# Attention: the output projection spread over both pairs, query matmuls ahead of the first value matmul, row sums divided in SBUF, bias added by VectorE

### What does this kernel compute?

```python
# attention
q, k, v = x @ Wq, x @ Wk, x @ Wv                  # 16 heads of 64
w = softmax(q k^T / sqrt(64))
x = layernorm(x + (w v) @ Wo + bo)
# feed-forward: a shared expert, and the best 2 of 16 routed ones
shared = silu(x @ Sg) * (x @ Su) @ Sd
probs = softmax(x @ Wr);  topk_p, topk_i = top_k(probs, 2)
routed = sum over e of cw[:, e] * (silu(x @ Wg[e]) * (x @ Wu[e])) @ Wd[e]
x = layernorm(x + routed + shared)
```

### Which lines change?

- The output projection of one block of 128 queries is split: its first half of 512 columns is computed in the even pair, the second half in the odd one, in M, one matmul on every second step from step 14 on. It starts with pair 8; transposes and logits follow two pairs later, in V, in even pairs alone (four transposes on each of steps 9 and 11, four router matmuls on each of steps 17 and 19).
- Five of a pair's eight query matmuls stand ahead of its first value matmul, the others on steps 1, 3 and 5; the query norm moves from step 18 to step 13.
- The spread row sums go to a buffer of their own, `dn2`, and are inverted there in place; before, the reciprocal was written to M in PSUM, one half after the other. On VectorE the division now follows the query copy, the normalisation, the turned copy and the query maximum.
- The bias is loaded to 128 partitions and added by VectorE to the residual row; before, it was a ninth matmul of one row.
- Block 27 is normalised, turned and routed after the loop; four bias additions for the last blocks stand ahead of the last division. `sq` has one buffer for two, `aT` 15 slots for 14.
- The cast of the expert weights is issued in 48 parts of a third of an expert (pairs 4 to 51) for 32 of a half (pairs 4 to 35). The scratch for the descriptors of software DMA is set to 8192.
- SyncE loads the next residual row ahead of the store of the turned block; the waits for the stores of block 27 move behind later stores.

```diff
--- before.py
+++ after.py
@@ -30,7 +30,7 @@
 SLICES = [1, 2, 3, 4, 5, 6, 7, 0]
 ORDER_A = ["K0", "K1", "K2", "N0", "K3", "N1", "K4", "N2", "K5", "N3", "K6", "N4",
            "K7", "N5", "V0", "N6", "V1", "N7", "V2", "V3", "V4", "V5", "V6", "V7"]
-NAT = 14
+NAT = 15
 NSTG = 24
 TILES = [16 * s + r for r in range(16) for s in range(3) if 16 * s + r < NRT]
 VB = 16 * 65
@@ -61,7 +61,7 @@
 
 
 def write_program(known):
-    nc = bass.Bass("TRN2", target_bir_lowering=False)
+    nc = bass.Bass("TRN2", target_bir_lowering=False, dynamic_dma_scratch_size=8192)
 
     xti = nc.dram_tensor("xti", [128, NCH * T], F32, kind="ExternalInput").ap()
     xrow = nc.dram_tensor("xrow", [T, D], F32, kind="ExternalInput").ap()
@@ -119,12 +119,13 @@
         x1 = sbt("x1", [128, 1024], BF16, sa)
         x1t = sbt("x1t", [128, 1024], BF16, sa)
         lall = sbt("lall", [128, NB * NE], F32, sa)
-        sq = sbt("sq", [128, 2 * QT], BF16, sa)
+        sq = sbt("sq", [128, QT], BF16, sa)
+        qs = sbt("qs", [128, 3 * QT], BF16, sa)
         wb = sbt("wb", [128, 8192], BF16, sa)
         pt = sbt("pt", [128, 3 * E2], BF16, sa)
-        qs = sbt("qs", [128, 3 * QT], BF16, sa)
         astg = sbt("astg", [128, E2], F32, sa)
         bob = sbt("bob", [128, 1024], BF16, sa)
+        dn2 = sbt("dn2", [128, E2], F32, sa)
         sa.close()
 
 
@@ -157,6 +158,7 @@
         c2 = sbt("c2", [128, NB], F32, sc)
         sl1 = sbt("sl1", [128, NB], U32, sc)
         sl2 = sbt("sl2", [128, NB], U32, sc)
+        sbt("gap_d", [128, 512], BF16, sc)
         rc01 = sbt("rc01", [128, 2 * 1024], F32, sc)
         xrw = sbt("xrw", [128, 2 * 1024], BF16, sc)
         sbt("gap_e", [128, 2048], BF16, sc)
@@ -329,8 +331,7 @@
 
             def q_norm(n, b):
                 pe.wait_ge(*at("qsq", n))
-                pe.matmul(b, onesq[:, :], sq[:, (n % 2) * QT:(n % 2 + 1) * QT],
-                          start=True, stop=True).then_inc(*sig("qnm", n))
+                pe.matmul(b, onesq[:, :], sq[:, :], start=True, stop=True).then_inc(*sig("qnm", n))
 
             def scores(m):
                 n, j = divmod(m, NJ)
@@ -361,19 +362,15 @@
 
             def wo_mm(blk, hf, k, b):
                 t, b4 = divmod(blk, 4)
-                if k == 0:
-                    if hf == 0:
-                        pe.wait_ge(*at("aw", t * NP + 7))
-                    if blk == 0 and hf == 0:
-                        pe.wait_ge(*at("wo", 0))
-                        pe.wait_ge(*at("bo", 0))
-                if k < NP:
-                    a = aslot(t * NP + k) + b4 * 128
-                    pe.matmul(b, at_[:, a:a + 128], wb[:, k * 1024 + hf * QT:k * 1024 + (hf + 1) * QT],
-                              start=(k == 0), stop=False)
-                else:
-                    pe.matmul(b, onesq[0:1, :], bob[0:1, hf * QT:(hf + 1) * QT],
-                              start=False, stop=True).then_inc(*sig("womm", (blk, hf)))
+                if blk == 0 and hf == 0 and k == 0:
+                    pe.wait_ge(*at("wo", 0))
+                if b4 == 0 and hf == 0:
+                    pe.wait_ge(*at("aw", t * NP + k))
+                a = aslot(t * NP + k) + b4 * 128
+                mm = pe.matmul(b, at_[:, a:a + 128], wb[:, k * 1024 + hf * QT:k * 1024 + (hf + 1) * QT],
+                               start=(k == 0), stop=(k == NP - 1))
+                if k == NP - 1:
+                    mm.then_inc(*sig("womm", (blk, hf)))
 
             def turn(blk, c, src, b):
                 tr = pe.transpose(b.bitcast(BF16)[:, c * 128:(c + 1) * 128],
@@ -387,43 +384,49 @@
                 if c == NCH - 1:
                     mm.then_inc(*sig("rmm", blk))
 
+            def next_q(n, j):
+
+                n2 = n + 2
+                if n2 >= NN:
+                    return
+                if j == 0:
+                    claim("V")
+                    for kc in range(5):
+                        q_mm(n2, kc, V)
+                elif j in (1, 3, 5):
+                    q_mm(n2, 5 + j // 2, V)
+                    freed["V"] = ("qe", n2)
+
             def background(n, j):
 
-                t, p = divmod(n, NP)
-                n2 = n + 2
-                if n > 0 and j == 0:
-                    freed["M"] = ("aw", n - 1)
-                if n2 < NN and j < 8:
-                    if j == 0:
+
+                if j > 0:
+                    next_q(n, j)
+                blk = (n - 10) // 2
+                if n >= 10 and n % 2 == 0:
+                    if j == 9:
+                        pe.wait_ge(*at("x1n", blk))
                         claim("V")
-                    q_mm(n2, j, V)
-                    freed["V"] = ("qe", n2)
-                if n2 < NN and j == 18:
+                    if j in (9, 11):
+                        for c in range(4):
+                            turn(blk, 2 * (j - 9) + c, x1, V)
+                        freed["V"] = ("xtv", blk)
+                    if j == 17:
+                        claim("V")
+                    if j in (17, 19):
+                        for c in range(4):
+                            route_mm(blk, 2 * (j - 17) + c, x1t, V)
+                        freed["V"] = ("lgv", blk)
+                if n + 2 < NN and j == 13:
                     claim("V")
-                    q_norm(n2, V)
-                    freed["V"] = ("qmx", n2)
-                if t == 0:
-                    return
-                blk = (t - 1) * 4 + p // 2
-                if p % 2 == 0 and j >= 14:
-                    hf, k = divmod(j - 14, 9)
-                    if k == 0:
-                        claim("MV"[hf])
-                    wo_mm(blk, hf, k, (M, V)[hf])
-                    freed["MV"[hf]] = ("rad", (blk, hf))
-                if p % 2 == 1 and 15 <= j < 19:
-                    if j == 15:
-                        pe.wait_ge(*at("x1n", blk))
+                    q_norm(n + 2, V)
+                    freed["V"] = ("qmx", n + 2)
+                if n >= 8 and j >= 14 and j % 2 == 0 and j < 30:
+                    blk = (n - 8) // 2
+                    if j == 14:
                         claim("M")
-                    turn(blk, 2 * (j - 15), x1, M)
-                    turn(blk, 2 * (j - 15) + 1, x1, M)
-                    freed["M"] = ("xtv", blk)
-                if p % 2 == 1 and 22 <= j < 24:
-                    if j == 22:
-                        claim("M")
-                    for c in range(4 * (j - 22), 4 * (j - 22) + 4):
-                        route_mm(blk, c, x1t, M)
-                    freed["M"] = ("lgv", blk)
+                    wo_mm(blk, n % 2, (j - 14) // 2, M)
+                    freed["M"] = ("rad", (blk, n % 2))
 
             pe.wait_ge(*at("cst", "all"))
             pe.wait_ge(*at("ones", 0))
@@ -447,19 +450,28 @@
             for m in range(NM):
                 if m + 2 < NM:
                     scores(m + 2)
+                if m % NJ == 0:
+                    next_q(m // NJ, 0)
                 values(m)
                 background(*divmod(m, NJ))
 
 
             TB = [psS[0], psS[1], psMV, psA]
-            freed["M"] = ("aw", NN - 1)
+            pe.wait_ge(*at("x1n", 27))
+            claim("V")
+            for c in range(NCH):
+                turn(27, c, x1, V)
+            pe.wait_ge(*at("xtv", 27))
+            for c in range(NCH):
+                route_mm(27, c, x1t, V)
+            freed["V"] = ("lgv", 27)
             claim("M")
             claim("V")
             pe.wait_ge(*at("E", NM - 1))
             for b in range(4):
                 blk = 28 + b
                 for hf in range(2):
-                    for k in range(NP + 1):
+                    for k in range(NP):
                         wo_mm(blk, hf, k, TB[b][:, hf * QT:(hf + 1) * QT])
             for b in range(4):
                 blk = 28 + b
@@ -764,24 +776,26 @@
             def divide(n):
                 ve.wait_ge(*at("dbc", n))
                 for h in range(2):
-                    if h == 1:
-                        ve.wait_ge(*at("am", n))
-                    ve.reciprocal(M[0:64, :], astg[64:128, h * QT:(h + 1) * QT]).then_inc(*sig("rcp", (n, h)))
+                    d = dn2[0:64, h * QT:(h + 1) * QT]
+                    ve.reciprocal(d, d).then_inc(*sig("rcp", (n, h)))
                     ve.wait_ge(*at("rcp", (n, h)))
                     if h == 0 and n >= NAT:
                         ve.wait_ge(*at("womm", (((n - NAT) // NP) * 4 + 3, 1)))
                     a = aslot(n)
                     op = ve.tensor_tensor(at_[h * 64:(h + 1) * 64, a:a + QT], astg[0:64, h * QT:(h + 1) * QT],
-                                          M[0:64, :], ALU.mult)
-                    if h == 0:
-                        op.then_inc(*sig("am", n))
-                    else:
-                        op.then_inc(*sig("aw", n))
+                                          d, ALU.mult)
+                op.then_inc(*sig("aw", n))
+
+            def bias_rows(blk, r):
```

(83 more changed lines are left out.)

### Where does the old version spend its time?

How to read it: one execution, slowest core, us unless ns; L and a number is a source line. 1 busy time by engine, 2 the same in 40 slices (tenths; PEclk the granted TensorE clock), 3 DMA queues, 4 the chain that set the end, 5 groups by cost and what they waited for, 6 DMA issues and landing times.

```text
span 3813.6 us, 53245 instructions; the slowest of 8 cores (3721.3 to 3813.6 us)
## 1 busy us (share of the span) xinstructions
PE 3369.0 (88%) x17216; PEld 1364.0 (36%) x17216; DVE 1223.3 (32%) x1387; ACT 2408.2 (63%) x2399; POOL 500.1 (13%) x753
## 2 busy tenths in 40 slices
PE   7985998999999988999999999997829899999797
PEld 3431222222222222222222222222304677777443
DVE  2321323333333332333333333333402322222233
ACT  1115998998998987999999999996001122222222
POOL 3320010010110101000000000000150000000243
PEclk9997999999999999999999999998959999999999
DMA  6248053444435444321111011223382545444565
GB/s 82 41 96 229 16 68 61 84 68 77 86 62 86 77 68 71 74 53 40 26 37 40 26 37 29 48 53 95 123 290 78 166 156 187 155 147 148 206 208 171
DMA packets 166932, 368.13 MB, mean 97 GB/s; under 512 B 16464, under 2 KB 82128, under 8 KB 159888
## 3 DMA queue, kind: packets, MB, share of 16 engines
q0 software_dynamic: 50272, 182.26, 23.1%
q1 hardware_dynamic: 116400, 182.46, 14.9%
HBM read 445.95 MB, written 158.60 MB: 159 GB/s over the span
## 4 chain that ended last, share of the span: by engine, by line
PE 74%; DMA 8%; DVE 6%; issue 4%; SPq 3%; another core or an unknown queue 3%; ACT 2%; POOL 1%; DVEq 0%; ACTq 0%; POOLq 0%
PE psA L357 16%; PE psS L344 16%; PE psA L359 10%; PE psS L568 4%; PE psS L573 3%; DMA wring<-moewb,widx 3%; SPq L1281 3%; PE psMV L372 3%; PE psS L512 3%; PE psS L517 3%; PE psMV L325 2%; DVE psMV L769 2%; DVE astg L762 2%; PE psA L586 2%
## 5 line engine op out<-in xcount | busy, mean ns | idle before, releaser
L649 ACT ACTIVATE pt<-psS,biasb 128x1024 bf16<-128x1024 f32 x2048 | 2143.4, 1133 | 240.5 <-PE psS L346 225.5
L357 PE MATMUL psA<-pt,va 128*65 128x512 bf16 x2048 | 842.9, 412 | 87.5 <-DVE astg L762 87.0
L344 PE MATMUL psS<-qs,kt 64*128 64x512 bf16 x2048 | 793.7, 388 | 43.7 <-ACT pt L649 2.0
L346 PE MATMUL psS<-qs,kt 64*128 64x512 bf16 x2048 | 806.6, 394 | 0.0
L359 PE MATMUL psA<-pt,va 128*65 128x512 bf16 x2048 | 793.3, 387 | 0.0
L769 DVE RECIPROCAL psMV<-astg 64x512 f32<-64x512 f32 x128 | 429.5, 3356 | 383.5 <-DMA astg<-sums 376.9
L660 ACT ACTIVATE ss<-psS 128x512 bf16<-128x512 f32 x158 | 94.2, 597 | 719.7 <-PE psS L573 381.9
L344 PEld LDWEIGHTS psS<-qs,kt 64*128 64x128 bf16 x2048 | 189.8, 93 | 884.9 <-issue 871.8
L357 PEld LDWEIGHTS psA<-pt,va 128*65 128x65 bf16 x2048 | 222.4, 109 | 568.1 <-issue 568.1
L1107 POOL TENSOR_TENSOR sq<-qs 128x512 bf16<-128x512 bf16 x64 | 66.4, 1037 | 1325.0 <-DVE qs L745 1325.0
L359 PEld LDWEIGHTS psA<-pt,va 128*65 128x65 bf16 x2048 | 230.6, 113 | 0.0
(11 more groups left out here) (193 smaller groups left out, 2711.4 us busy)
## 6 DMA issues: line engine op xcount, KB each, us to landing
moewb<-moew POOLq DMA_DIRECT2D x32, 1536.0 KB, 13.9
xsd<-zer SPq DMA_DIRECT2D x47, 512.0 KB, 6.7
xsr<-xsd SPq DMA_DIRECT2D x47, 512.0 KB, 4.3
ysd<-yst SPq DMA_DIRECT2D x94, 256.0 KB, 2.3
astg<-sums SPq DMA_DIRECT2D x64, 256.0 KB, 3.5
out<-rcf SPq DMA_DIRECT2D x32, 512.0 KB, 4.6
wq<-wqi POOLq DMA_DIRECT2D x63, 256.0 KB, 4.0
xt<-xti POOLq DMA_DIRECT2D x15, 1024.0 KB, 12.2
```

The source lines that it names most:

```text
L344: pe.matmul(psS[m % 2][:, 0:QT], kt[0:64, k:k + 128], qs[0:64, q:q + QT], start=True, stop=True)
L346: pe.matmul(psS[m % 2][:, QT:E2], kt[64:128, k:k + 128], qs[64:128, q:q + QT], start=True, stop=True).then_inc(*sig("S", m))
L357: pe.matmul(psA[0:65, 0:QT], va[:, v:v + 65], pt[:, o:o + QT], start=(j == 0), stop=(j == NJ - 1))
L649: ac.activation(pt[:, o:o + E2], psS[m % 2][:, :], AF.Exp, bias=biasb[:, n % 4:n % 4 + 1], scale=0.125).then_inc(*sig("E", m))
```

### How long did it take before?

| what | value |
|---|---|
| time, median of 3 | 3793.82 us (3782.71 to 3807.93) |
| the profiled execution | 3815.18 us, span 3813.6 us on its slowest core |
| spans of the 8 cores | 3721.3 to 3813.6 us |
| PE busy | 3369.0 us, 88% |
| ACT busy | 2408.2 us, 63% |
| DVE busy | 1223.3 us, 32% |
| POOL busy | 500.1 us, 13% |
| exponentials, first to last start | 272.0 to 2648.8 us |

### What was predicted before the run?

The prediction took ScalarE's exponentials and TensorE to run nearly level, attention being 2143.4 us of exponentials plus 240.5 idle. Gains of 140 + 45 - 10 = 175 us gave 3620 us, range 3560 to 3690.

### Faster or slower?

The edit saved 5.7% of the run time.

The kernel takes 3581.89 us (median of four) against 3791.84 before: ratio 0.9433, 95% interval 0.9394 to 0.9472, about 210 us less. Predicted were 3620 us, 3560 to 3690. Ratios, and the medians of the experiments, are of executions in which no die was slowed.

A forecast was written before the change was run, and what follows sets the result against it.

The forecast's parts named there:

- Five query matmuls go into the wait for the copy.: Pair boundary, where ScalarE idles 0.90 us and the first value matmul waits for the PSUM copy; part of the 140 us.
- The projection on every second step lets a late step catch up.: Projection spread over both pairs, so the next step catches up a late one; part of the 140 us.
- The 140 predicted: Attention pairs: an undisturbed pair falls from 35.8 to 33.3 us (32.4 + 0.9), 2.5 x 56 pairs = 140 us.
- Stalls behind the row sums: half of them, 45 us.: Row sums' DRAM trip no longer holds query copy and normalised rows; half the 1.4 us a pair, 0.7 x 64 = 45.
- 10 us back at the end.: After the loop, block 27 and four bias additions ahead of the last division cost 10 us, an estimate.
- the lower clock more often, or GpSimd held up: Denser TensorE clocked lower, or GpSimd delaying loads and squares: 3.3 us a pair lost, 3820 us; slower 0.06.

### Why was the prediction right?

The main cause of the 210 us is in TensorE's order of work within a pair. Attention is 64 pairs of heads, and VectorE copies each pair's result out of PSUM; in pairs that nothing disturbs, the time from one copy to the next fell from 35.2 and 36.4 us, by turns, to 33.0. Over pairs 7 to 62 that is 151 us (28 x (35.2 + 36.4) less the 1854.0 measured) of the 220 between the first and the last copy on the slowest cores. Another 66 us are stalls behind row sums that come late from their trip through DRAM: 49 in pairs 7 to 62 and 17 in pair 1. VectorE's new order makes late sums harmless. By parts:

- **"Five query matmuls go into the wait for the copy."** Right. With the queries put back behind the value matmuls every pair took 33.85 us and the kernel 49 us more.
- **"The projection on every second step lets a late step catch up."** Right. With eight consecutive steps the pairs took 33.6 us (33 us in all); with the whole projection in the even pair those pairs took 35.3 us (67 us in all), 1.055 us a step for 1.011 and 0.86 us more at the boundary.
- **What the sum held without naming it: the lower clock.** I took the 35.8 us of two undisturbed pairs as steps and a boundary of 0.90 us. The other boundary, from even to odd, was dearer: TensorE waited 1.75 us behind its run of projection matmuls, and then worked at a granted 0.62 of its clock over 4.5 us. Odd pairs took 35.2 us against the 33.8 of pairs without a projection, 28 x 1.4 = 39 us of the 151. With the boundary's fill put alone into the kernel before, the granted clock was 1.00 there and odd pairs fell to 33.1 us, 0.8 for the wait and 1.3 for the slow steps. With both orders undone in the changed kernel, the wait was 1.75 us again behind all 28 even pairs and the clock lower behind 18 of them; the odd pairs took 35.3 us behind the lower clock and 33.8 behind the full one. The parts come to 45 (fill, 56 x 0.8) + 63 (spread, 28 x 2.25) + 39 (clock) = 147 of the 151 us. The 140 predicted came near because the loss had been read from the whole pair, not built from its causes.
- **"Stalls behind the row sums: half of them, 45 us."** The mechanism was right, the size too small, and the half had no reason behind it. With the division moved back ahead of the query copy, four late trips made pairs of 37 to 39 us where the same late trips had left 33.0 to 33.3, and pair 1 took 60.1 us for 44.8: 19 of the 49 us and 15 of the 17 came back. The other 30 no run prices: in the kernel before more trips were late, and the reciprocals went to a bank that the projection waits for. In pair 1 the sums are late since SyncE issues 18 to 21 DMAs that zero a buffer ahead of them, before and after; the 44.7 us it still takes are 11.7 more than its neighbours. How many trips are late differs from core to core: over 3 us were 3 to 13 of 64 on a core before (13 on the slowest) and 1 to 4 after. Why fewer is open. The cast of the expert weights, which shares the DMA engines with the sums, follows the query maximum, and this no longer waits for the division; the cast is now issued 15.6 us ahead of the next copy, not 9.7 to 12.8, and lands in 8.8 us, not 13.9. Timeline of GpSimd, before and after (the next copies start at 680.29 and 676.26):

```profile
670.48 0.60 POOL L1194 DMA_DIRECT2D moewb<-moew  x1 [0.18 <-issue]
```

```profile
660.69 0.61 POOL L1214 DMA_DIRECT2D moewb<-moew  x1 [0.17 <-issue]
```

  But casts of the old size, with the division first and issued 9.5 us ahead, left 5 to 11 late trips on a core, and issued 15.5 us ahead, in the new order, 4 or 5; so neither the size nor the earlier issue is shown to be the cause. With casts of the old size in the new order the kernel took 3581.1 us, so the smaller casts are worth nothing by themselves.
- **"10 us back at the end."** This term failed. From the last copy to the first matmul of the shared expert it is 45.9 us before and 45.2 after: the division starts later (12.4 us behind the copy, not 8.0), but the projections behind it are shorter, without bias matmuls and with seven of the eight matmuls of the first half block done before the division ends.
- **The rival, "the lower clock more often, or GpSimd held up".** It didn't come: the denser TensorE had a granted 1.00, not 0.97, over the stage, and no pair from 7 to 62 took over 33.5 us. The lower clock had come behind bare waits of 1.75 us, and behind none that query matmuls fill; not behind every bare one, and what decides between these is open.

So 140 + 45 - 10 = 175 us predicted stands against 151 + 66 + 3 (pairs 2 to 6 and the last) = 220 us on the two profiled cores, and 210 in the medians. The 151 are the same on every core; the stalls are those of the slowest, and pairs 7 to 62 lost 11 to 49 us to them from core to core. (All 28 odd pairs are counted at 35.2 us; four of them had no slow start, so that some 6 us of the 151 belong to the stalls.)

The parts don't add up one by one. The boundary's fill alone, in the kernel before, took off some 1%: the shorter pairs left the division where it was, and the disturbed pairs lost 110 us where they had lost 49. What a shorter pair gains is kept only if the late sums are out of the way too. Not undone by themselves, and so unpriced, are the bias on VectorE, the reciprocals' own buffer, the smaller descriptor scratch, and the place of block 27.

### What carries over to other kernels?

Where two engines run level, put optional work on every second step and into the waits that exist anyway, and not in a run that ends at a boundary: here the run cost 2.25 us a pair, and a bare wait behind it up to 1.4 more. Order an engine's program by what others wait for: work that waits for a DMA goes behind everything that doesn't need it. Read the time from pair to pair over the whole stage, and on every core: the undisturbed period, the disturbed ones and the alternation (35.2, 36.4) each have a cause of their own, and a part tried alone may lose to another what it gains.

### What did the runs show of the hardware?

- A wait of 1.75 us behind a dense run was followed by matmuls of 0.63 for 0.38 us, one of 1.09 us in the same trace wasn't. Equal waits are not followed by the same clock: it fell behind 25 of 28 waits of 1.75 us in the kernel before, behind 18 of 28 with both orders undone in the changed kernel, and behind 8 of 28 where the projection also waited for its bank. The Trainium skill (TensorE: Matmul & The Clock Gate, Part 1) states the two levels of 1.2 and 2.4 GHz and that the number of slow matmuls differs from run to run of one kernel; the traces agree, and show it from pair to pair within one execution.
- A DMA of 4 KB of row sums took 1.3 us to the next issue, and behind some pairs with a cast of 1.5 MB under way 3.3 to 9.5 us, though another engine had issued that. In one such stretch of the kernel before the 16 DMA engines were busy 0.77 of the time and the trip took 6.2 us; in one without a late trip, 0.18. Most casts made no trip late. The Trainium skill (DMA: Bandwidth & Descriptors, Issuing engines are not separate DMA queues) says that DMAs of all engines share the same 16 DMA engines; the late trips agree.
